# Cross-attention on one core: how the maximum-score units and the value products are laid out between the steps of a three-bank score ring

## The edit

Four things are changed in the cross-attention, none in what is computed. The 6404 keys are cut for the max units into 13 chunks of 494 (the last of 476) instead of 12 of 512 and one of 260. A step is now given max units by its own number, not by that of the even step before it: where even steps got 2 or 1 and odd steps none (2, 0, 2, 0, 1, 0, ...), now hardly any step gets more than one (1, 1, 1, 0, 1, 1, ...), as many in all. The value tiles that an odd step may take are those whose slots lie `2 * VALUE_LAG` = 4 slots further back. And the pause between heads, in which no value tile was placed until 6 slots of the new head had passed, gives way to the rule that the first tile of a head comes at least two steps after the last tile of the one before.

```diff
-HOLD = 6
+MAX_CHUNK = 494
+VALUE_LAG = 2
+HEAD_GAP = 2
...
 def entries_through(op):
-    slots = slots_through(op - op % 2)
+    slots = slots_through(op)
...
 def tiles_through():
-    done, total = [], 0
+    done, total, head_end = [], 0, 0
     for op in range(NOPS):
         if op % 2 == 1 and op >= 3:
-            slots = slots_through(op - 2)
-            ready = tiles_in(slots)
-            if slots % HEAD_SLOTS < HOLD:
-                ready = min(ready, NTILE * (slots // HEAD_SLOTS))
-            total = max(total, min(ready, total + 2))
+            ready = tiles_in(max(0, slots_through(op - 2) - 2 * VALUE_LAG))
+            for _ in range(2):
+                next_head = total > 0 and total % NTILE == 0
+                if total < ready and not (next_head and op < head_end + HEAD_GAP):
+                    total += 1
+                    if total % NTILE == 0:
+                        head_end = op
         done.append(total)
     return done
...
                 c, j = u // 4, u % 4
-                width = min(CHUNK, M - CHUNK * c)
+                width = min(MAX_CHUNK, M - MAX_CHUNK * c)
...
-                                   keys(rows, h, CHUNK * c, CHUNK * c + width), start=True, stop=True)
+                                   keys(rows, h, MAX_CHUNK * c, MAX_CHUNK * c + width), start=True, stop=True)
...
                 c, j = u // 4, u % 4
-                width = min(CHUNK, M - CHUNK * c)
+                width = min(MAX_CHUNK, M - MAX_CHUNK * c)
                 dve.tensor_reduce(mx[:, h % 2, c, :, j], mxb[:, w % 2, :, 0:width], AX.X, ALU.max)\
```

## The computation

```python
q = (x @ Wq + bq).reshape(1024, 16, 8);  k = (ctx @ Wk + bk).reshape(6404, 16, 8);  v = (ctx @ Wv + bv)...
attn = softmax(einsum('bthd,bshd->bhts', q, k) / sqrt(8), axis=-1)
out  = einsum('bhts,bshd->bthd', attn, v).reshape(b, t, 128)
x    = x + (out @ Wo + bo)        # then a feed-forward layer or a layer norm
```

## Baseline

| what | value |
|---|---|
| median time (3 runs) | 4594.65 us (4591.18 to 4597.89) |
| the profiled execution: its time, its span | 4605.47 us, 4603.5 us |
| TensorE (PE) busy | 3836.9 us, 83% |
| VectorE (DVE) busy | 3455.6 us, 75% |
| ScalarE (ACT) busy | 2867.1 us, 62% |
| mean granted TensorE clock | 0.878 of full speed |
| DMA | mean 25 GB/s |

### Its profile

How to read it: one execution, slowest core, us unless ns; L and a number is a source line. 1 busy time by engine, 2 the same in 40 slices (tenths; PEclk the granted TensorE clock), 3 DMA queues, 4 the chain that set the end, 5 groups by cost and what they waited for, 6 DMA issues and landing times. The chain is left out here.

```text
span 4603.5 us, 83947 instructions
## 1 busy us (share of the span) xinstructions
PE 3836.9 (83%) x34296; PEld 1292.0 (28%) x34358; DVE 3455.6 (75%) x3306; ACT 2867.1 (62%) x4073; POOL 258.4 (6%) x183
## 2 busy tenths in 40 slices
PE   6897489999999965899999999389838999999996
PEld 2564122222222212222222222145412222222221
DVE  4332389989989715989999895489839999998981
ACT  0332147778877841678778788245424777877884
POOL 3000100000000010000000000234310000000000
PEclk9556679999999985899999999699957999999998
DMA  2000401111111013111111100200040111011100
GB/s 87 1 0 0 85 12 25 25 25 18 20 25 25 4 32 69 24 25 17 22 25 25 23 15 4 52 13 5 3 85 12 25 25 25 15 24 25 25 4 20
DMA packets 54250, 113.98 MB, mean 25 GB/s; under 512 B 9424, under 2 KB 44368, under 8 KB 48912
## 3 DMA queue, kind: packets, MB, share of 16 engines
q1 hardware_dynamic: 53904, 109.09, 13.4%
HBM read 83.46 MB, written 25.50 MB: 24 GB/s over the span
## 5 line engine op out<-in xcount | busy, mean ns | idle before, releaser
L1537 DVE TENSOR_REDUCE chunk_max<-max_scores 128x2 f32<-128x1024 f32 (+1 forms) x2496 | 2801.3, 1179 | 325.4 <-PE max_scores L1420 304.6
L1518 ACT ACTIVATE probs<-scores 128x512 f32<-128x512 f32 (+1 forms) x3231 | 2475.9, 809 | 664.0 <-PE scores L1446 634.3
L1473 PE MATMUL values_sum<-probs,values 128*9 128x256 f32 x19584 | 1402.7, 392 | 1.7 <-ACT probs L1518 1.7
L1446 PE MATMUL scores<-queries,key_ring 49*128 49x512 bf16 x4800 | 1251.4, 392 | 80.7 <-ACT probs L1518 48.9
L1420 PE MATMUL max_scores<-key_ring,queries 48*128 48x512 bf16 (+1 forms) x4992 | 949.7, 396 | 246.5 <-DVE chunk_max L1537 195.0
L1473 PEld LDWEIGHTS values_sum<-probs,values 128*9 128x9 f32 x19584 | 383.8, 90 | 852.9 <-issue 575.3
L1446 PEld LDWEIGHTS scores<-queries,key_ring 49*128 49x128 bf16 x4800 | 309.8, 94 | 912.3 <-ACT probs L1518 762.3
L1420 PEld LDWEIGHTS max_scores<-key_ring,queries 48*128 48x128 bf16 x4992 | 245.6, 95 | 681.9 <-DVE chunk_max L1537 618.8
L1059 ACT ACTIVATE probs<-scores 128x512 f32<-128x512 f32 x256 | 138.4, 592 | 106.1 <-PE scores L1011 106.1
L1085 DVE TENSOR_REDUCE chunk_max<-max_scores 128x1024 f32 (+1 forms) x128 | 154.9, 1213 | 21.4 <-PE max_scores L967 21.3
L1548 DVE COPY values_sum_s<-values_sum 128x256 f32<-128x256 f32 x48 | 20.0, 416 | 187.7 <-PE values_sum L1473 187.7
(11 more groups left out here) (179 smaller groups left out, 2054.3 us busy)
## 6 DMA issues: line engine op xcount, KB each, us to landing
key_ring<-k_parts SPq DMA_DIRECT2D x96, 300.2 KB
key_ring<-k_parts SPq DMA_DIRECT2D x96, 200.1 KB
k_parts<-k_part SPq DMA_DIRECT2D x108, 128.0 KB, 2.3
key_ring<-k_parts SPq DMA_DIRECT2D x96, 100.1 KB
o_whole<-values_sum_s SPq DMA_DIRECT2D x48, 128.0 KB, 9.2
queries<-q_parts SPq DMA_DIRECT2D x36, 128.0 KB
context<-in_ctx_t SPq DMA_DIRECT2D x1, 3202.0 KB, 17.0
q_parts<-q_part SPq DMA_DIRECT2D x12, 256.0 KB, 2.8
```

Source lines behind the costliest of these rows:

```text
L1446: return pe.matmul(sc[:, g % 3, :], keys(rows, h, P * t, P * (t + 1)), qb[rows, q], start=True, stop=True)
L1473: mm = pe.matmul(acc[32 * b:32 * b + WV, 0:QBLOCK], vb[rows, h, t, :], pr[rows, slot, QBLOCK * (b % 2):QBLOCK * (b % 2 + 1)], start=(t == ...
L1518: act.activation(pr[:, a % RING:a % RING + b - a, :], sc[:, a % 3:a % 3 + b - a, :], ACT.Exp)\
L1537: dve.tensor_reduce(mx[:, h % 2, c, :, j], mxb[:, w % 2, :, 0:width], AX.X, ALU.max)\
```

## Measured

Faster: a run takes 3.0% less time than it did.

The changed kernel takes 4458.06 us (4457.39 to 4458.70, 4 runs) against 4593.67 us before (4591.18 to 4597.89, 4 runs): a ratio of 0.9698, 95% interval 0.9683 to 0.9712. It is 136 us faster, where 95 us had been forecast, and inside the range given. The profiled execution took 4458.45 us (span 4456.5 us). The one profiled before took 4605.47 us, 12 us over its median, so differences between the two profiles come out a little too large: the span fell by 147.0 us where the median fell by 136 us.

A forecast was written before the change was run, and what follows sets the result against it. The prediction took TensorE with its waits to bound the cross-attention; some 95 us from single units, some 5 from chunks, at most 1.7 from lag and some from head boundaries were summed as 90 to 100 us: 4500 us, range 4425 to 4575.

The forecast's parts named there:

- the forecast's largest term: Cross-attention, TensorE's wait before max units: one unit a step was to remove half of 195.0 us, some 95 us.
- TensorE, standing before max units, bounds the stage: Cross-attention: TensorE, 93% busy, bounds the stage together with its waits, the largest before max units, 246.5 us idle.
- half of the 195 us goes, some 95 us: Cross-attention: spacing max units one a step halves TensorE's 195.0 us wait ended by VectorE's reduction.
- the reason given for the rest: Max units: part of the 195.0 us stays because VectorE then runs at over 92% load with only two buffers.
- The other reason given: Cross-attention: part of TensorE's wait for VectorE turns into waiting for ScalarE's banks; no separate size given.
- half of 195.0, 5 and 1.7 us: Gains claimed over the span: wait before max units halved, short-unit gaps some 5 us, value-tile lag at most 1.7 us.
- the clock of 0.97: TensorE's clock inside a cross-attention, stated beside its 93% busy share; no gain was claimed from it.
- The evener head boundary: Between heads in the cross-attention: a more even boundary may give some us, no figure set.
- the lag at most 1.7 us: Value tiles in the cross-attention: placing them further back removes at most TensorE's 1.7 us wait before them.
- The even chunks change no total and are worth 5 us: Max units: a head's 52 units stay at 61.3 us; only VectorE's gaps at four short units go, some 5 us.
- The strongest way to the other side, 4630 us: Odd steps: a unit meeting busy VectorE stalls TensorE and delays ScalarE's slots, about 4630 us; chance of slower 0.11.

## Looking back

### Why the direction was right and the size too small

**The main cause.** The gain has two halves of like size, and the forecast held only one. TensorE's idle time in the cross-attentions fell by 73.9 us, mostly before max units (score matmuls that VectorE reduces to row maxima), where it waited for VectorE. Its busy time fell by 73.6 us for the same matmuls, because its clock no longer falls to 1.2 GHz at the head boundaries: 61 us at half clock in the first cross-attention before, 0 us after. With the new placing of the value tiles (the products of exponentials and values) alone, the kernel took 4534.2 us (ratio 0.9864), TensorE's busy time fell by 62.4 us and its idle time by only 8.6 us. With the double units (two max units in one step) put back into the changed kernel, where the clock stays up, it took 4516.5 us (ratio 0.9817 against 0.9698): the double units by themselves cost 1.2%, some 55 us. But they act on the clock too: with single units alone in the kernel before, the time was 4492.6 us (ratio 0.9774), TensorE's busy time fell by 61.1 us and its idle time before max units by 61.5 us. That is three quarters of the whole gain.

That the time fell well inside the range of 4425 to 4575 us is in part luck: the forecast's largest term was nearly twice too large, and a cause that it did not have made up for it.

**TensorE, standing before max units, bounds the stage: right.** The kernel before idled 246.5 us there, 195.0 us of them ended by VectorE. After: 180.2 and 142.4 us.

**With one unit a step, half of the 195 us goes, some 95 us: right in mechanism, too large.** 52.6 us went in the profiles of before and after. Putting the double units back alone brings 47.1 us of this wait and some 55 us of time. VectorE's load was the reason given for the rest, and it fits, though no run lightened that load: its busy share between 1000 and 1100 us rose from 90.15% to 96.50%, and 142.4 us of TensorE's wait for it stay. The other reason given, that a part of the wait would turn into TensorE waiting for ScalarE's banks, did not come: that wait fell from 48.9 to 19.5 us, and with single units alone to 39.5 us. The sum was also loose: half of 195.0, 5 and 1.7 us are 104 us before the head boundary is counted, and 90 to 100 us were written.

**The clock: the step that is missing.** The forecast took the clock of 0.97 as a property of the stage. It was an average of 1.00 and of falls to 0.50, of some 7 us or half that, at nearly every head boundary (12 of 14 in the first cross-attention), and both parts of the change act on what comes just before them. At the boundary that was looked at, the pause between heads gave an odd step no value tiles, so that TensorE ran ahead and idled 0.69 us for ScalarE; the double units around it added waits of 0.72 and 0.53 us. Then the clock fell, and two value tiles took 1.89 us instead of 1.05. Either cure works in part: with single units alone 17 of the 61 us stay, with the new placing of the value tiles alone 7, in the changed kernel none. With the pause put back into the changed kernel 17 us return, and the time is 4482.8 us (ratio 0.9744 against 0.9698); a part of that is another wait, 12.5 us over the span, since pause and lag together let ScalarE run out of places for its exponentials. That removing the pause or the double units removes falls is shown by these runs; which of the waits sets off a single fall is not.

The Trainium skill says of this gate, in "TensorE: Matmul & The Clock Gate", section "Part 1: The HAM clock gate", that the throttled clock is the default, that activity releases it, and that there are two levels. On the levels the trace agrees: in stretches of 4 us no granted clock of the kernel before is under 0.50, and the 0.73 between 1344 and 1348 us is 0.96 in its first half and 0.50 in its second.

**The evener head boundary gives "some us", the lag at most 1.7 us: the first far too small, the second right.** The new placing of the value tiles alone, with the pause gone and the lag in, was worth 1.36% (1.20 to 1.53%), some 62 us. Its lag isn't what does it: the changed kernel without the lag took 4450.8 us, ratio 0.9681 (0.9664 to 0.9697), the same within the intervals.

**The even chunks change no total and are worth 5 us: the total is right, the worth too small.** A unit of 988 elements took 1181 ns in the trace, as had been worked out (1180) from 1220 ns for 1024 and 695 ns for 520, and VectorE's busy time for them stayed at 2790 against 2801 us. But the even chunks alone gave 0.52% (0.36 to 0.69%), 24 us. The forecast had read 12.4 us of VectorE's gaps at the four short units in 700 us of one cross-attention and put 5 us on the whole kernel without saying why so little of it counts; with even chunks alone, VectorE's idle time before its reductions fell by 23.2 us. TensorE's busy time was 28.1 us down in that profile and the half clock in the first cross-attention 51 instead of 61 us, but executions of the kernel before differ by as much in their mean clock (0.878 to 0.884, against 0.881 to 0.883 with even chunks), so how the 24 us divide is open.

The slope between the two shapes is (1220 - 695) / 504 = 1.042 ns an element. The Trainium skill, "VectorE: DVE Perf Modes", section "The TRN2 errata", gives (120 + elements) cycles at 0.96 GHz from PSUM to SBUF, by which an estimate for 1024 elements is 1192 ns. The slope agrees; the measured instruction, 1220 ns, is 28 ns longer, and the measurement decides.

**The parts don't add up, and shouldn't.** Alone, single units gave 2.26%, the placing of the tiles 1.36% and the chunks 0.52%, 4.1% in all; together they gave 3.0%. Each removes some of the same half-clock stretches, and what is gone can't be removed again: single units took away 44 and the placing 54 of the 61 us in the first cross-attention.

**The strongest way to the other side, 4630 us, didn't come.** The forecast said that a unit in an odd step stands ahead of the value tiles, and that TensorE would stand oftener than before if it met a busy VectorE there. The trace of the changed kernel has waits of 0.50 us of that kind (at 1002.1 and 1011.7 us), and ScalarE's slots came late behind them by 1.1 and 1.3 us. But in all TensorE stood fewer times for VectorE before max units, and less long (us in total, times, longest; before, then after), and ScalarE's idle time before its slots fell from 664.0 to 552.5 us.

```profile
PE max_scores L1420 <- DVE chunk_max L1537: 195.0, 350, 1.0
...
PE max_scores L1424 <- DVE chunk_max L1541: 142.4, 312, 1.0
```

### What to carry to other kernels

A mean clock below 1.00 in a steady stage is worth cutting into stretches of a few microseconds: if it is made of full clock and short falls at one recurring place, the waits there can cost more than their own idle time (here 73.6 us of slower matmuls went, about as much as the 73.9 us of idle time that went in all). In this kernel it paid to give units that go through a two-deep ring one to a step rather than two to every other (2.26% alone), and not to leave a step between two heads without value tiles (1.36% alone, with the lag). When single parts of a change add up to more than the whole, look for a cost that each of them removes, and price each part in the presence of the others.

### What the runs showed of the hardware that was not expected

The clock fell at places where TensorE still had most of the time busy: 3.28 us of the 4 ahead of the stretch with the fall in the kernel before, and 3.17 us of 4 in the changed kernel with the pause put back. No single wait ahead of it was longer than 0.72 us in the first of these. And the same picture did not always bring a fall. With single units alone, one head boundary had 2.79 us busy of 4, an odd step without value tiles and waits of 0.53 and 0.69 us, and kept its clock (columns as above, the clock third from the end):

```profile
1256.00:1260.00 4.00, 2.79 (x28) 0.65 (x27) 4.00 (x5) 2.55 (x4) 0.00 (x0) 1.00 1.01 130
1260.00:1264.00 4.00, 4.00 (x48) 1.22 (x45) 4.00 (x4) 3.33 (x5) 0.00 (x0) 1.00 0.81 124
```

Busy time in the trace is thus no sure sign of a coming fall, and what exactly sets it off was not settled. While the clock was down in the kernel before, the other engines stood too: in the first 4 us fully at half clock ScalarE was busy 1.64 us and VectorE 1.90 us, where it had been 3.00 and 4.00 us in the 4 us ahead.
